# Three of eight channels of a long FIR filter moved to GpSimd, a pipelined gate MLP, and a store moved to another queue

## The chip, the cores and the metric

One Trainium2 chip, all 8 NeuronCores, one launch. Each core computes one half of the sequence of one of the four batch items (2048 of 4096 rows) and nothing is exchanged between cores. The metric is the device time in microseconds of the slowest core.

## The reference, cut to what matters

The layer is a layernorm, then attention (a delta rule with convolutions and gates) plus an FFN with FP4 rounding, both added to the input. The change touches the part that turns the value tensor `v` into two FIR outputs and fuses four streams with a gate:

```python
short = fir_conv(v_direct, fir_short_w)      # 3 taps per channel
long  = fir_conv(v_direct, fir_long_w)       # 63 taps per channel
# gate: W1 (1088 x 2048), exact gelu, W2 (2048 x 16), softmax with a floor
flat  = [stats(t).reshape(b, l, -1) for t in (short, long, delta, value)]
gate_in = jnp.concatenate([hidden] + flat, axis=-1)
hmid  = jax.nn.gelu(gate_in @ W1 + b1, approximate=False)
logits = (hmid @ W2 + b2).reshape(b, l, H, 4)
...
o = p[..., 0:1] * short + p[..., 1:2] * long + p[..., 2:3] * delta + p[..., 3:4] * v_direct
o = rms_norm(o, norm_w)
return o.reshape(B, L, H * DV) @ Wo
```

## The kernel before, in words

The kernel is written as phases with a barrier of all engines between them. A first phase makes q, k, v and spills them to DRAM, a second runs the delta rule (and, in its gaps, rounds the FFN weights), a third is the one that the change touches (called the fusion phase here, all code from `t4l = []` to the barrier), and the last two are the FFN. All data are fp32.

Instructions are put into one list per engine by a small class `Prog`, in program order. `P.ins` adds an instruction, `P.wait` a wait, `P.token(e)` gives a point of engine `e` that others can wait for. On VectorE (VectorE is DVE in the profile) every instruction is followed by a drain (L69 is the line that emits it). `ld` is a DMA issued by SyncE (SP), `st` one issued by GpSimd (POOL), unless `eng=` says otherwise.

The fusion phase runs over 8 windows (`ti`) of 256 rows. A window does, in a strict chain:

1. SyncE loads the window of `v` with 62 columns of history (`vwin`, 8 channel blocks `ci` of 128 channels each, channels on partitions) and `xnw`, the normalised input. It waits for the end of the window before.
2. VectorE runs the filters, channel block after channel block: `shrt` (L1210, then two taps L1214) and `lng` (L1218, then 62 taps L1222). Each tap is one `scalar_tensor_tensor` of 128x256 that multiplies a shifted slice of `vwin` by a weight per partition and adds the running sum, so one tap waits for the tap before. TensorE, ScalarE and GpSimd have no work then.
3. For each half `s` of 128 rows: TensorE transposes `shrt`, `lng`, `vwin` and ScalarE copies them out (L1239, L1244); VectorE makes the statistics (L1255 to L1278); TensorE transposes them (L1281), and the gate MLP runs over 16 column tiles `mi` of W1: eight matmuls over `xnw` (L1288) and one over the statistics (L1291) into bank psQ0, gelu on ScalarE into `hmid` (L1295), one matmul with W2 into psQ1 (L1299). There is one `hmid` and one bank, so tile `mi+1` starts only after tile `mi`'s W2 matmul. An fp32 matmul shows as two matmul instructions in the trace. Then softmax, the weighted sum, the norm, and the output projection Wo (L1360, L1372) with the residual added by VectorE (L1377) into `otm`, also called `y1t`.
4. GpSimd stores that to `y1_s` (the `st` after `ty1`), and VectorE and SyncE wait for the store to land before they go on.

GpSimd executes no arithmetic of this kernel: its work is the issue of DMAs.

## Time and profile before

| what | value |
|---|---|
| median of the runs of before | 18528.57 us (18521.07 to 18536.08) |
| the profiled execution's own time | 18486.08 us |
| its span, slowest core (core 3) | 18484.4 us |
| spans of all cores | 18403.2 to 18484.4 us |
| mean granted TensorE clock of the cores | 0.628 to 0.637 of full speed |
| busy: TensorE / VectorE / ScalarE / GpSimd | 8760.2 / 7990.6 / 985.1 / 561.2 us |

The profile follows one execution on the slowest core. Busy shares are averages over phases with different limits; what a change is worth in the fusion phase is read from the rows of that phase.

### The profile page before, as it was taken

How to read it: one execution, taken by the hardware profiler on the slowest of the kernel's cores; microseconds unless marked ns; L12 is line 12 of the kernel's file. 1: busy time of each engine (PE TensorE's matmuls, PEld its weight loads, DVE VectorE, ACT ScalarE, POOL GpSimd, SP SyncE). 2: the span in 40 equal slices, each digit the busy share in tenths (PEclk: the TensorE clock that was granted, in tenths of full speed). 3: DMA queues.
4: the chain of work that ended last, by engine and by line, in shares of the span. 5: the costliest groups of instructions: out<-in, count | busy, mean ns of one | idle time of the engine just before them, and what ended most of it. 6: DMA issues, size and time to landing. Idle time of an engine off the chain costs nothing.

```text
span 18484.4 us, 136997 instructions; the slowest of 8 cores (18403.2 to 18484.4 us)
## 1 busy us (share of the span) xinstructions
PE 8760.2 (47%) x42878; PEld 5035.2 (27%) x42878; DVE 7990.6 (43%) x15867; ACT 985.1 (5%) x3169; POOL 561.2 (3%) x1052
## 2 busy tenths in 40 slices
PE   4645555544545445555560231132123177776665
PEld 1222211333433333443340221122112133334222
DVE  3344444344343444333436446645654645553000
ACT  1111111000000000000000000000000000000000
POOL 0000000000000000000000000000000000001111
PEclk8767766555555555555555665566566577877666
DMA  1000000000000000000001000000000010000111
GB/s 49 20 20 26 25 25 25 17 23 19 16 19 15 26 22 21 19 20 21 20 16 38 10 12 6 7 12 6 9 10 12 6 36 30 21 21 28 57 55 59
DMA packets 279450, 417.17 MB, mean 23 GB/s; under 512 B 59430, under 2 KB 189414, under 8 KB 277642
## 3 DMA queue, kind: packets, MB, share of 16 engines
q1 hardware_dynamic: 132426, 200.62, 3.4%
q0 software_dynamic: 50688, 138.55, 2.1%
q10 hardware_dynamic: 95616, 69.25, 1.2%
q8 instruction: 349, 5.72, 0.1%
q14 instruction: 371, 3.04, 0.1%
HBM read 266.62 MB, written 141.62 MB: 22 GB/s over the span
## 4 chain that ended last, share of the span: by engine, by line
DVE 40%; PE 35%; issue 8%; DMA 6%; DVEq 3%; ACT 3%; ACTq 2%; POOL 1%; SPq 1%; POOLq 0%
DVE lng L1222 10%; PE psB L519 4%; PE psF L1523 3%; PE psQ L1288 3%; PE psW L1037 2%; DVEq L69 2%; DVE gqa L685 2%; PE psB L1523 2%; PE psB L961 2%; DVE gqa L682 1%; PE psQ L1372 1%; ACTq L62 1%; SPq L265 1%; DMA hqk<-hqT_s 1%; DVE upb L1050 1%
## 5 line engine op out<-in xcount | busy, mean ns | idle before, releaser
L1222 DVE SCALAR_TENSOR_TENSOR lng<-vwin,firw_l,lng 128x256 f32<-128x256 f32 x3968 | 1920.7, 484 | 307.6 <-issue 13.3
L1239 PE MATMUL psQ<-identt,shrt 128*128 128x128 f32 x128 | 27.5, 353 | 2522.7 <-DVEq L103 2506.2
L1239 PEld LDWEIGHTS psQ<-identt,shrt 128*128 128x128 f32 x128 | 18.2, 179 | 2539.4 <-issue 2539.4
L1288 PE MATMUL psQ<-xnw,w_t 128*128 128x128 f32 x4096 | 600.7, 307 | 8.3 <-ACTq L62 8.3
L1537 DVE TENSOR_TENSOR y<-y,psB 128x512 f32<-128x512 f32 x8 | 5.5, 687 | 1376.0 <-DMA y<-y_s 1047.2
L1523 PE MATMUL psF<-wdk,hqk 128*128 128x512 f32 x1056 | 591.4, 721 | 0.0
L1523 PE MATMUL psB<-wdk,hqk 128*128 128x512 f32 x352 | 319.9, 1063 | 571.1 <-DMA hqk<-hqT_s 446.9
L1037 PE MATMUL psW<-upb,PTt 128*32 128x256 f32 (+3 forms) x896 | 418.2, 565 | 339.0 <-DVEq L62 339.0
L900 PE MATMUL psW<-Lp,Up 32*32 32x32 f32 x4096 | 405.4, 237 | 364.4 <-DVEq L62 364.4
L1288 PEld LDWEIGHTS psQ<-xnw,w_t 128*128 128x128 f32 x4096 | 556.2, 218 | 12.5 <-issue 12.5
L519 PE MATMUL psB<-xnT,wk_t 128*128 128x512 f32 x1024 | 526.9, 680 | 60.5 <-DVEq L62 44.8
L1050 DVE SCALAR_TENSOR_TENSOR upb<-psW,lamcol,upb 32x256 f32<-32x256 f32 x448 | 215.9, 482 | 727.3 <-PE psW L1044 434.3
L900 PEld LDWEIGHTS psW<-Lp,Up 32*32 32x32 f32 x4096 | 384.3, 150 | 370.7 <-issue 370.7
L519 PE MATMUL psB<-xnT,wv_t 128*128 128x512 f32 x1024 | 467.2, 617 | 28.2 <-DVEq L62 28.2
L1458 PE MATMUL psB<-wgk,xq 128*128 128x512 f32 (+1 forms) x768 | 403.1, 691 | 163.5 <-DMA wuk<-wuT_s 117.3
L925 PE MATMUL psW<-Dst,i32t 32*32 32x32 f32 x4096 | 405.5, 237 | 98.9 <-DVEq L62 98.9
L1304 DVE TENSOR_TENSOR ptile<-b2t_t,psQ 128x16 f32<-128x16 f32 x16 | 2.7, 171 | 984.6 <-PE psQ L1299 984.6
L1458 PE MATMUL psF<-wgk,xq 128*128 128x512 f32 (+1 forms) x768 | 406.1, 696 | 46.2 <-ACTq L62 46.2
L925 PEld LDWEIGHTS psW<-Dst,i32t 32*32 32x32 f32 x4096 | 384.4, 150 | 105.6 <-issue 105.6
L450 PE MATMUL psT<-identt,xn_tm 128*128 128x128 f32 x256 | 69.6, 428 | 723.2 <-DVEq L62 689.8
L927 PE MATMUL psW<-Dst,Lp 32*32 32x32 f32 x4096 | 405.9, 236 | 0.0
L903 PE MATMUL psW<-Up,Lp 32*32 32x32 f32 x4096 | 405.9, 236 | 0.0
(387 smaller groups left out, 16394.7 us busy)
## 6 DMA issues: line engine op xcount, KB each, us to landing
wdk<-wdT_s SPq DMA_DIRECT2D x88, 512.0 KB
hqT_s<-hqbuf POOLq DMA_DIRECT2D x352, 64.0 KB, 1.9
hqk<-hqT_s POOLq DMA_DIRECT2D x352, 64.0 KB, 3.0
x_tm<-x SPq DMA_DIRECT2D x32, 512.0 KB
khat_s<-kbuf POOLq DMA_DIRECT2D x64, 256.0 KB, 2.7
v_s<-vbuf POOLq DMA_DIRECT2D x64, 256.0 KB, 2.3
kw<-khat_s SPq DMA_DIRECT2D x128, 128.0 KB
vw<-v_s SPq DMA_DIRECT2D x128, 128.0 KB
```

Source lines behind the costliest of these rows:

```text
L69: E.drain()
L519: TT(lambda E, wt=wt, ki=ki, mi=mi, pb=pb: E.matmul(psP[pb][:], wt[:, ki * 1024 + mi * 128: ki * 1024 + (mi + 1) * 128], xnT[:, ki * 512:( ...
L900: TT(lambda E, L_t=L_t, U_t=U_t, rb=rb, cb=cb: E.matmul(psW2[rb:rb + 32, cb:cb + 32], U_t, L_t, start=True, stop=True, tile_position=(rb, ...
L903: TT(lambda E, L_t=L_t, U_t=U_t, rb=rb, cb=cb: E.matmul(psW2[rb:rb + 32, 256 + cb:256 + cb + 32], L_t, U_t, start=True, stop=True, tile_po ...
L925: TT(lambda E, i_t=i_t, D_t=D_t, outap=outap, tp=tp: E.matmul(outap, i_t, D_t, start=True, stop=False, tile_position=tp))
L927: TT(lambda E, L_t=L_t, D_t=D_t, outap=outap, tp=tp: E.matmul(outap, L_t, D_t, start=False, stop=True, tile_position=tp), inc=(cc == 3 and ...
L1037: TT(lambda E, h=h, j=j, nk=nk: E.matmul(psW1[32 * (j % 4):32 * (j % 4) + 32, 0:256], PTt[0:nk, 0 * 256 + j * 32: 0 * 256 + j * 32 + 32], ...
L1050: V(lambda E, h=h, j=j: E.scalar_tensor_tensor(upb[32 * (j % 4):32 * (j % 4) + 32, (h * 2 + j // 4) * 256 + 0:(h * 2 + j // 4) * 256 + 256 ...
L1222: V(lambda E, ci=ci, base=base, j=j: E.scalar_tensor_tensor(lng[:, ci * 256:(ci + 1) * 256], vwin[:, base + j: base + 256 + j], firw_l[:, ...
L1288: TT(lambda E, mi=mi, ki=ki, s=s: E.matmul(psQ0[:, 0:128], w1_t[:, ki * 2048 + mi * 128: ki * 2048 + (mi + 1) * 128], xnw[:, ki * 256 + s ...
L1458: TT(lambda E, m=m, kc=kc, nsz=nsz, pr=pr: E.matmul(psF[pr * 2][:, 0:nsz], xq5[:, kc * 2048 + m * 128: kc * 2048 + (m + 1) * 128], wgk[:, ...
L1523: TT(lambda E, mm_=mm_, nn=nn, kc=kc, pb=pb: E.matmul(psF[mm_ * 2 + nn][:, 0:512], hqk[pb][:, mm_ * 128:(mm_ + 1) * 128], wdk[pb][:, nn * ...
```

## The change

It has three parts. (a) Of the 8 channel blocks of the long filter, the first three (`CPL = 3`) go to GpSimd. GpSimd has no fused multiply-add here: each tap is a `tensor_scalar` into a scratch tile `tmpP` and a `tensor_tensor` that adds it to `lng`, each with a drain. TensorE, SyncE and VectorE wait for both engines afterwards. VectorE keeps all eight short filters and five long ones. (b) The gate MLP gets three PSUM banks in turn, two `hmid` tiles, and W2's matmul of tile `mi-1` is placed behind W1's matmuls of tile `mi`; W2's matmuls count on a semaphore of their own, `w2s`. (c) The store to `y1_s` is issued by ScalarE instead of GpSimd.

```diff
-    for _ps in ("p5at0", "p5at1"):
+    for _ps in ("p5at0", "p5at1", "w2s"):
...
-    hmid = sb4("hmid", 128, 128)
+    hmid2 = [sb4("hmidA", 128, 128), sb4("hmidB", 128, 128)]
+    tmpP = sb4("tmpP", 128, 256)
...
+        CPL = 3
+        if ti == 0:
+            tflg = P.token("vector")
+            P.wait("gpsimd", tflg)
+        P.waits("gpsimd", tl4)
+        for ci in range(CPL):
+            base = ci * 318
+            P.ins("gpsimd", lambda E, ci=ci, base=base: (E.tensor_scalar(
+                lng[:, ci * 256:(ci + 1) * 256], vwin[:, base + 0: base + 256],
+                firw_l[:, ci * 63 + 0: ci * 63 + 1], None, op0=OP.mult), E.drain()))
+            for j in range(1, 63):
+                P.ins("gpsimd", lambda E, ci=ci, base=base, j=j: (E.tensor_scalar(
+                    tmpP[:], vwin[:, base + j: base + 256 + j],
+                    firw_l[:, ci * 63 + j: ci * 63 + j + 1], None, op0=OP.mult), E.drain()))
+                P.ins("gpsimd", lambda E, ci=ci: (E.tensor_tensor(
+                    lng[:, ci * 256:(ci + 1) * 256], lng[:, ci * 256:(ci + 1) * 256],
+                    tmpP[:], op=OP.add), E.drain()))
+        gfir = P.token("gpsimd")
         for ci in range(8):
...
+            if ci < CPL:
+                continue
             V(lambda E, ci=ci, base=base: E.tensor_scalar(
...
         tfir = P.token("vector")
-        P.wait("tensor", tfir)
-        P.wait("sync", tfir)
+        P.waits("tensor", [tfir, gfir])
+        P.waits("sync", [tfir, gfir])
+        P.waits("vector", [gfir])
...
-            for mi in range(16):
...
+            g_tok = {}
+            w1tok = {}
+            gbanks = [psQ0, psB0, psB1]
+            for mi in range(17):
+                if mi < 16:
+                    bank = gbanks[mi % 3]
+                    P.wait("tensor", g_tok.get(mi - 3))
+                    for ki in range(8):
+                        TT(lambda E, mi=mi, ki=ki, s=s, bank=bank: E.matmul(
+                            bank[:, 0:128], w1_t[:, ki * 2048 + mi * 128: ki * 2048 + (mi + 1) * 128],
+                            xnw[:, ki * 256 + s * 128: ki * 256 + s * 128 + 128], start=(ki == 0), stop=False))
+                    TT(lambda E, mi=mi, bank=bank: E.matmul(
+                        bank[:, 0:128], w1_t[0:64, 8 * 2048 + mi * 128: 8 * 2048 + (mi + 1) * 128],
+                        stF[0:64, 0:128], start=False, stop=True), inc=True)
+                    w1tok[mi] = ("tensor_t", P.cnt["tensor_t"])
+                if mi >= 1:
+                    mp = mi - 1
+                    P.wait("tensor", g_tok[mp])
+                    P.cnt["w2s"] += 1
+                    P.ins("tensor", lambda E, mp=mp: E.matmul(
+                        psQ1[:, 0:16], hmid2[mp % 2][:],
+                        w2_t[:, mp * 16:(mp + 1) * 16], start=(mp == 0), stop=(mp == 15)).then_inc(P.sem["w2s"], 1))
+                if mi < 16:
+                    P.wait("scalar", w1tok[mi])
+                    if mi >= 2:
+                        P.wait("scalar", ("w2s", P.cnt["w2s"]))
+                    P.ins("scalar", lambda E, mi=mi, bank=gbanks[mi % 3]: E.activation(
+                        hmid2[mi % 2][:], bank[:, 0:128], AF.Gelu,
+                        bias=b1c[:, mi:mi + 1], scale=1.0), inc=True)
+                    g_tok[mi] = ("scalar_t", P.cnt["scalar_t"])
+            P.wait("vector", ("w2s", P.cnt["w2s"]))
...
-            P.wait("gpsimd", ty1)
-            st(y1_s[T0 + s * 128: T0 + (s + 1) * 128, :], y1t[:])
-            P.wait("vector", ("gpsimd_d", P.cnt["gpsimd_d"]))
-            P.wait("sync", ("gpsimd_d", P.cnt["gpsimd_d"]))
+            P.wait("scalar", ty1)
+            tspill = st(y1_s[T0 + s * 128: T0 + (s + 1) * 128, :], y1t[:], eng="scalar")
+            P.wait("vector", tspill)
+            P.wait("sync", tspill)
```

GpSimd's order where the fusion phase begins, after the last stores of `delta_s`. Before, its next rows were the sixteen stores of `y_s` (the trace's name for `y1_s`); these are the first rows of the change:

```order
L268 DMA delta_s<-osb 128x256 [waits vector_t,gpsimd_d] x63
L1216 TENSOR_SCALAR lng<-vwin,firw_l 128x256 [waits sync_t,vector_t,scalar_t,tensor_t,gpsimd_t,sync_d]
L1220 TENSOR_SCALAR tmpP<-vwin,firw_l 128x256
L1223 TENSOR_TENSOR lng<-lng,tmpP 128x256
L1220 TENSOR_SCALAR tmpP<-vwin,firw_l 128x256
L1223 TENSOR_TENSOR lng<-lng,tmpP 128x256
```

A window has 3 rows of L1216 and 186 each of L1220 and L1223 on GpSimd, 375 in all; the first of each window waits for SyncE's loads (sync_d), and none waits for VectorE behind the first window.

TensorE in the gate MLP before, from its first tile (psQ is the name of psQ0 and psQ1 in these rows):

```order
L1281 MATMUL psQ<-identt,sq 64x128 [waits scalar_t,vector_t]
L1288 MATMUL psQ<-xnw,w_t 128x128 [waits scalar_t]
L1288 MATMUL psQ<-xnw,w_t 128x128 x7
L1291 MATMUL psQ<-stF,w_t 128x128
L1299 MATMUL psQ<-w_t,hmid 128x16 [waits scalar_t]
L1288 MATMUL psQ<-xnw,w_t 128x128 x8
```

and the same place now (psB is psB0 and psB1):

```order
L1303 MATMUL psQ<-identt,sq 64x128 [waits scalar_t,vector_t]
L1316 MATMUL psQ<-xnw,w_t 128x128 [waits scalar_t]
L1316 MATMUL psQ<-xnw,w_t 128x128 x7
L1319 MATMUL psQ<-stF,w_t 128x128
L1316 MATMUL psB<-xnw,w_t 128x128 x8
L1319 MATMUL psB<-stF,w_t 128x128
L1327 MATMUL psQ<-w_t,hmidA 128x16 [waits scalar_t]
L1316 MATMUL psB<-xnw,w_t 128x128 x8
```

Tile 1's W1 matmuls now stand ahead of tile 0's W2 matmul, and so on to the end, where W2 of tile 15 stands alone. On ScalarE the store stands behind the last copies of the output projection and ahead of the next half's copies:

```order
L1401 COPY onF<-psQ 128x128 [waits tensor_t]
L1401 COPY onF<-psQ 128x128 x3
L268 DMA y_s<-otm 128x1024 [waits vector_t,scalar_d]
L1266 COPY stm<-psQ 128x128 [waits tensor_t]
L1266 COPY stm<-psQ 128x128 x3
```

The copies of the next half's transposes have to wait until ScalarE has issued the store.

## Rows read from the trace of the kernel before

**Rows 1.** The page, chain that ended last: shares by engine, by line.

```profile
DVE 40%; PE 35%; issue 8%; DMA 6%; DVEq 3%; ACT 3%; ACTq 2%; POOL 1%; SPq 1%; POOLq 0%
DVE lng L1222 10%; PE psB L519 4%; PE psF L1523 3%; PE psQ L1288 3%; PE psW L1037 2%; DVEq L69 2%; DVE gqa L685 2%; PE psB L1523 2%; PE psB L961 2%; DVE gqa L682 1%; PE psQ L1372 1%; ACTq L62 1%; SPq L265 1%; DMA hqk<-hqT_s 1%; DVE upb L1050 1%
```

**Rows 2.** Busy time by stretch: fusion phase, one window's filters, one gate MLP.

```profile
core 3: us, PE busy (x) PEld busy (x) DVE busy (x) ACT busy (x) POOL busy (x), PEclk, DMA share, GB/s
9800.00:14950.00 5150.00, 1185.66 (x6160) 898.73 (x6160) 2831.44 (x6513) 280.48 (x929) 8.51 (x16) 0.60 0.03 11
10444.45:10737.50 293.05, 0.00 (x0) 0.00 (x0) 253.48 (x528) 0.00 (x0) 0.00 (x0) 0.50 0.00 0
10794.40:10855.00 60.60, 48.54 (x320) 43.54 (x320) 0.34 (x2) 7.18 (x17) 0.00 (x0) 0.87 0.00 1
```

**Rows 3.** Groups by line, whole fusion phase: busy, mean ns | idle before.

```profile
L1222 DVE SCALAR_TENSOR_TENSOR lng<-vwin,firw_l,lng 128x256 f32<-128x256 f32 x3968 | 1920.7, 484 | 307.6 <-issue 13.3
L1299 PE MATMUL psQ<-w_t,hmid 128*128 128x16 f32 x512 | 100.5, 272 | 182.9 <-ACTq L62 182.9
L1218 DVE TENSOR_SCALAR lng<-vwin,firw_l 128x256 f32<-128x256 f32 x64 | 22.6, 353 | 5.3 <-issue 0.4
L1295 ACT ACT_TABLE_LOAD x16 | 20.5, 1283 | 75.6 <-PE psQ L1291 75.6
```

**Rows 4.** Timeline, VectorE, one channel block of the filters and the next's start.

```profile
10444.45 0.35 DVE L1210 TENSOR_SCALAR shrt<-vwin,firw_s 128x256 f32<-128x256 f32 x1 [17.19 <-DMA xnw<-xnT_s]
10444.88 1.05 DVE L1214 SCALAR_TENSOR_TENSOR shrt<-vwin,firw_s,shrt 128x256 f32<-128x256 f32 x2
10446.01 0.35 DVE L1218 TENSOR_SCALAR lng<-vwin,firw_l 128x256 f32<-128x256 f32 x1
10446.44 34.57 DVE L1222 SCALAR_TENSOR_TENSOR lng<-vwin,firw_l,lng 128x256 f32<-128x256 f32 x62
10481.08 0.35 DVE L1210 TENSOR_SCALAR shrt<-vwin,firw_s 128x256 f32<-128x256 f32 x1
```

**Rows 5.** Timeline, TensorE, where the same window's transposes start.

```profile
10737.59 1.09 PE L1239 MATMUL psQ<-identt,shrt 128*128 128x128 f32 x4 [311.20 <-DVEq L103]
```

**Rows 6.** GpSimd's groups of this phase and of the program's start, by form.

```profile
L268 POOL DMA_DIRECT2D y_s<-otm x16 | 8.5, 532 | 5175.0 <-DVEq L103 5175.0
L190 POOL MEMSET const-float32-1.0<- 128x1 f32 x1 | 0.1, 99 | 0.0
```

**Rows 7.** Timeline, VectorE late in the phase before: a 128x256 TENSOR_TENSOR.

```profile
9700.55 0.42 DVE L1031 TENSOR_TENSOR GTt<-psB,ghm 128x256 f32<-128x256 f32 x1 [0.93 <-PE psB L1025]
```

**Rows 8.** Timeline, gate MLP: tiles 1 and 2, then tiles 4 and 5.

```profile
10801.30 3.76 PE L1288 MATMUL psQ<-xnw,w_t 128*128 128x128 f32 x16
...
10806.83 3.37 PE L1288 MATMUL psQ<-xnw,w_t 128*128 128x128 f32 x16
...
10814.75 2.03 PE L1288 MATMUL psQ<-xnw,w_t 128*128 128x128 f32 x16
10816.71 0.29 PEld L1291 LDWEIGHTS psQ<-stF,w_t 64*128 64x128 f32 x2
10816.71 0.48 PE L1291 MATMUL psQ<-stF,w_t 64*128 64x128 f32 x2
10817.30 0.37 ACT L1295 ACTIVATE hmid<-psQ,b1c_t 128x128 f32<-128x128 f32 x1 [2.92 <-PE psQ L1291]
10817.80 0.30 PEld L1299 LDWEIGHTS psQ<-w_t,hmid 128*128 128x128 f32 x2 [0.79 <-issue]
10817.83 0.37 PE L1299 MATMUL psQ<-w_t,hmid 128*128 128x16 f32 x2 [0.63 <-ACTq L62]
10818.02 1.87 PEld L1288 LDWEIGHTS psQ<-xnw,w_t 128*128 128x128 f32 x16
10818.05 2.03 PE L1288 MATMUL psQ<-xnw,w_t 128*128 128x128 f32 x16
```

**Rows 9.** Who waited for whom, fusion phase: us in total, times, longest.

```profile
DVE ptile L1304 <- PE psQ L1299: 984.6, 16, 62.0
```

**Rows 10.** Timeline around a store of y_s, between two windows.

```profile
10426.57 0.69 DVE L1377 TENSOR_TENSOR otm<-xtile,psQ 128x512 f32<-128x512 f32 x1 [7.46 <-PE psQ L1372]
10427.99 0.54 POOL L268 DMA_DIRECT2D y_s<-otm  x1 [163.08 <-DVEq L103]
10431.13 0.80 SPq L265 DMA_DIRECT2D vwin<-v_s  x2
```

More of the change, by code:

```diff
@@ L1284, in build_nc @@
             P.wait("tensor", ("scalar_t", P.cnt["scalar_t"]))
-            for mi in range(16):
-                for ki in range(8):
-                    TT(lambda E, mi=mi, ki=ki, s=s: E.matmul(
-                        psQ0[:, 0:128], w1_t[:, ki * 2048 + mi * 128: ki * 2048 + (mi + 1) * 128],
-                        xnw[:, ki * 256 + s * 128: ki * 256 + s * 128 + 128], start=(ki == 0), stop=False))
-                TT(lambda E, mi=mi: E.matmul(
-                    psQ0[:, 0:128], w1_t[0:64, 8 * 2048 + mi * 128: 8 * 2048 + (mi + 1) * 128],
-                    stF[0:64, 0:128], start=False, stop=True), inc=True)
-                P.wait("scalar", ("tensor_t", P.cnt["tensor_t"]))
-                P.ins("scalar", lambda E, mi=mi: E.activation(
-                    hmid[:], psQ0[:, 0:128], AF.Gelu,
-                    bias=b1c[:, mi:mi + 1], scale=1.0), inc=True)
-                P.wait("tensor", ("scalar_t", P.cnt["scalar_t"]))
-                TT(lambda E, mi=mi: E.matmul(
-                    psQ1[:, 0:16], hmid[:],
-                    w2_t[:, mi * 16:(mi + 1) * 16], start=(mi == 0), stop=(mi == 15)), inc=(mi == 15))
@@ L1302, in build_nc @@
-            P.wait("vector", ("tensor_t", P.cnt["tensor_t"]))
+            g_tok = {}
[28 more added lines that the diff above has]
+                    g_tok[mi] = ("scalar_t", P.cnt["scalar_t"])
```

## The prediction

> **What bounds the kernel now.** I read the chain that ended last first [rows 1]: the taps of the long filter (L1222, VectorE) are the largest single line of the whole program, 10% of the span, and the gate MLP's first matmuls (L1288) another 3%. Then the busy table by stretch [rows 2]: the fusion phase takes about 5150 us, and in one window's filter stretch of 293 us VectorE runs 528 instructions while TensorE, ScalarE and GpSimd run none. In the gate MLP's stretch of 60.6 us it is TensorE that works and VectorE that waits. So the phase is a chain in which one engine works at a time, and an edit is worth what it takes from the link it touches. Nothing outside this phase is changed.
>
> **Part (a), the filters.** A channel block of before takes 10481.08 - 10444.45 = 36.63 us [rows 4]: 1.56 us for the short filter (to 10446.01) and 35.07 for the long one. Eight make 293.0 us, and the transposes begin right behind, at 10737.59 [rows 5]. VectorE keeps 8 x 1.56 + 5 x 35.07 = 187.8 us a window. If GpSimd ended earlier than that, the stretch would lose 105.2 us, 842 us in 8 windows. That is the most that this part can give.
>
> GpSimd has 3 x (63 + 62) = 375 instructions in that time, so it stays under VectorE only below 0.50 us each, drain included, and under the stretch of before only below 293.0 / 375 = 0.78 us. The trace shows no arithmetic on this engine; its rows are DMA issues of 0.53 us and a 128x1 memset of 0.10 us [rows 6]. From below I bound it by VectorE's own durations: 0.353 us for a `tensor_scalar` and 0.42 us for a `tensor_tensor` of this shape [rows 3, 7], on average 0.39 us. From above I take twice the DMA issue row, 1.07 us, because two operands have to pass and each instruction is drained. I take the row of the engine itself, 0.53 us, which is also the one nearest the middle: 375 x 0.53 = 199 us a window.
>
> The second question is whether the two engines run beside each other. In 187.8 us VectorE does 326 taps of 0.484 us and 13 multiplications of 0.353 us, in all 162.4 us busy, and the rest is the gap of 0.074 us behind each [(307.6 - 13.3) / 3968, rows 3]. Nearly all are instructions with two inputs in SBUF, and GpSimd's read SBUF as well. No stretch of before has both engines computing, so the overlap is unknown too: from none at all (162.4 + 199 = 361 us, each one's gaps lying under the other's instruction) to complete (the longer of 187.8 and 375 x (0.53 + 0.074) = 227 us). I take turns, 361 us: both engines have instructions of half a microsecond and gaps of a seventh of that, so if they exclude each other at all there is hardly a free slot. The stretch then grows by 68.4 us a window, 547 us in all.
>
> A rule of the Trainium skill speaks for this choice (page SBUF — State Buffer, section Who interferes with whom): a VectorE instruction with two SBUF inputs contends with a GpSimd instruction that reads SBUF, since they share a port pair that is locked for a whole instruction. No row of before can show that; by that rule the sum is the 361 us above, and without it 227. Another of its pages (GPSIMD Engine Reference, section Performance versus the Vector engine) gives 4497 ns for a `tensor_tensor` of 2048 fp32, so an estimate of some 0.56 us for 256, and calls one-input work nearly line rate.
>
> The new waits (TensorE, SyncE, VectorE for GpSimd) hold back exactly what follows the filters: the transposes, the load of `dtm`, and the statistics. All wait for the later of the two engines, so there is no second cost. GpSimd itself has nothing else queued in the phase.
>
> **Part (b), the gate MLP.** In the steady state at the high clock (twice the rate of tile 1) a tile takes 10818.05 - 10814.75 = 3.30 us, at the low clock 10806.83 - 10801.30 = 5.53 us [rows 8]. Of the 3.30 us, sixteen matmul instructions of W1 take 1.96 us (0.1225 each), the two over the statistics 0.245 at the same pace, so W2 could start at 10816.96. It starts at 10817.83: 0.87 us in which TensorE waits for gelu. Now the next tile's W1 matmuls (2.2 us) stand there, gelu with its hand-overs (10817.19 to 10817.83, 0.64 us) ends beneath them even though it also waits for the W2 matmul before (0.2 us), and tile 15 alone still pays it. That is 15 x 0.87 = 13.1 us. ScalarE's table load of 1.28 us ahead of the first gelu stood on the path [rows 3] and now lies under tile 1, which at the low clock takes over 4 us. Together 14.4 us, 16 times: 230 us. VectorE's wait of 984.6 / 16 = 61.5 us [rows 9] should fall to 47. From below the idle time booked before W2 gives 182.9 x 15/16 = 171 us [rows 3] without the table load. The part of each loop at the low clock is about 14 us of time (10794 to 10808); if it stays as long, a little more of the work falls into it and the gain stays within 1 us a loop of this. I take 230.
>
> **Part (c), the store.** Between VectorE's last addition (ends 10427.26) and SyncE's first load (10431.13) pass 3.9 us [rows 10]. This is on the path once a window; in the first half the store hides under the next transposes. GpSimd's issue is 0.54 us of it. If ScalarE's issue and landing were half a microsecond quicker, that is 4 us in all; as much could be lost by ScalarE's copies behind the issue. I count 0 (bounds +-8).
>
> **The sum.** 547 - 230 + 0 = +317 us against the profiled execution, 18486 + 317 = 18803. Its time was 42.5 us under the median of the runs, so against the median it is 18529 + 317 = about 18850 us, 1.7% slower.
>
> **The rivals.**
>
> *Side by side.* GpSimd and VectorE do not hinder each other, and GpSimd needs 227 us a window. The stretch falls by 66 us, 8 x 66 = 528, with (b) 758 us less: 17770. At VectorE's own durations it would be 375 x (0.39 + 0.074) = 174 us, VectorE would end last at 187.8, and the gain would be 842 + 230: 17457. For it: the engines have separate queues, and part (a) has no order between them. Against: the reads of both, and two instructions per tap.
>
> *GpSimd is simply slow.* No exclusion is needed: a drained GpSimd instruction of 1.0 us makes 375 us a window, 82 more than before, 656 in all, less 230: +426, so 18955, slower by 2.3%. It decides from 0.78 us an instruction on. For it: the drain behind every one of two dependent instructions per tap, each a short one. Against: a DMA issue, its only regular row, takes 0.53. With turns on top (162 + 375 = 537) it would be 20250; I hold that to be a tail.
>
> *Part (b) gives nothing*, since the clock rises later or W2 queues behind W1: then the first case costs +547, 19076. The rows speak against it, since TensorE only gets denser.
>
> **How the numbers follow.** Turns or partial turns, within 18350 to 19500: 0.50, of it 0.27 slower by over 2% (above 18899), 0.21 within 2%, 0.02 faster. Side by side: 0.25, of it 0.22 faster by over 2%. GpSimd slow without exclusion: 0.17, of it 0.09 slower. Part (b) without effect: 0.08, of it 0.03 slower. That makes faster 0.24, within 2% 0.37, slower 0.39; 2% is about what a measurement of this kernel can tell from no change. The range reaches from 17800, where side by side at the taken duration lies, to 19500, which is GpSimd at about 0.7 us an instruction with full turns (162 + 262 = 424 us, +1048 - 230 = +818, 19350) and a little more; some 0.1 lies beyond either end. The first case's own range straddles the 2% line.
>
> **What would show it.** Taps of VectorE with a mean well above 484 ns while GpSimd works, and 484 after it has ended, mean turns; 484 throughout means side by side. GpSimd's last instruction against VectorE's in a window tells which ends the stretch, and the start of the transposes its length (361 forecast). In the gate MLP the idle time before W2 should be nearly gone and VectorE's wait about 47 us. The forecast is wrong if the taps stay at 484 ns, or if GpSimd's instructions take over 0.8 us by themselves.

## The result, and the profile after

The change is slower: 18926.23 us (median of 9 runs) against 18530.11 us (8 runs of before beside it), a ratio of 1.021 with a 95% interval of 1.0189 to 1.0231. The forecast was 18850 us, with 17800 to 19500 as its range. The slowdown is clear of the noise; whether it is more than 2% is not, since the interval lies on both sides of 1.02. A kernel on all 8 cores has a second, slower state in some of its executions, and all medians and ratios here are of executions outside it. The profiled execution took 18917.63 us, 432 us more than that of before. Its slowest core is core 6, and all rows of after below are that core's.

The page's chain that ended last, shares of the span by engine and by line:

```profile
PE 34%; DVE 28%; POOLq 14%; issue 8%; DMA 6%; ACT 2%; DVEq 2%; ACTq 2%; POOL 2%; SPq 1%
POOLq L1222 8%; POOLq L1225 6%; PE psB L519 4%; PE psF L1559 3%; PE psW L1037 2%; DVE gqa L685 2%; PE psB L1559 2%; PE psB L961 2%; PE psB L1316 2%; DVEq L69 1%; DVE gqa L682 1%; PE psQ L1408 1%; ACTq L62 1%; SPq L265 1%; DMA hqk<-hqT_s 1%
```

Where VectorE's taps stood first [rows 1], now GpSimd's two lines stand (L1222 and L1225 are where its multiplication and its addition end with their drains), 14% of the span. VectorE's taps are not among these lines at all. The filter stretch is bound by GpSimd.

The busy table by stretch: the time in which both engines filter, then the rest of the same window's stretch, up to just before the transposes:

```profile
core 6: us, PE busy (x) PEld busy (x) DVE busy (x) ACT busy (x) POOL busy (x), PEclk, DMA share, GB/s
10503.84:10734.64 230.80, 0.00 (x0) 0.00 (x0) 205.54 (x339) 0.00 (x0) 195.24 (x225) 0.50 0.00 0
10740.00:10881.00 141.00, 0.00 (x0) 0.00 (x0) 0.00 (x0) 0.00 (x0) 118.33 (x144) 0.50 0.00 0
```

VectorE runs its 339 instructions in the first part and none in the 141 us of the second: when VectorE ends, at 10734.64, GpSimd has some 150 of its 375 still to do. Both engines are busy for over 84% of the first part, 205.54 and 195.24 us out of 230.8, so for at least 170 us of it both are busy at once. The groups over the whole fusion phase, against those of before [rows 3]:

```profile
L1243 DVE SCALAR_TENSOR_TENSOR lng<-vwin,firw_l,lng 128x256 f32<-128x256 f32 x2480 | 1520.2, 613 | 185.1
L1220 POOL TENSOR_SCALAR tmpP<-vwin,firw_l 128x256 f32<-128x256 f32 x1488 | 1377.5, 926 | 252.5 <-issue 252.5
L1223 POOL TENSOR_TENSOR lng<-lng,tmpP 128x256 f32<-128x256 f32 x1488 | 1151.2, 774 | 219.0 <-issue 0.2
```

A tap pair on GpSimd costs 0.926 + 0.774 us and the gaps of 0.170 and 0.147 ahead of them (252.5 and 219.0 over 1488), in all 2.02 us. VectorE's tap is 613 ns instead of 484: it is hindered, by a quarter. GpSimd's own additions in this window, first up to VectorE's end and then behind it, with its multiplications behind it:

```profile
L1223 POOL TENSOR_TENSOR lng<-lng,tmpP 128x256 f32<-128x256 f32 x111 | 89.7, 808 | 16.3
L1223 POOL TENSOR_TENSOR lng<-lng,tmpP 128x256 f32<-128x256 f32 x75 | 54.2, 723 | 11.1
L1220 POOL TENSOR_SCALAR tmpP<-vwin,firw_l 128x256 f32<-128x256 f32 x74 | 68.4, 925 | 12.5 <-issue 12.5
```

Alone, GpSimd's multiplication takes as long as beside VectorE, and its addition 0.72 instead of 0.81 us. The timeline of the window's start, of a place where both engines work, and of the start of the transposes:

```profile
10503.84 0.35 DVE L1229 TENSOR_SCALAR shrt<-vwin,firw_s 128x256 f32<-128x256 f32 x1 [16.14 <-DMA xnw<-xnT_s]
10503.90 1.08 POOL L1216 TENSOR_SCALAR lng<-vwin,firw_l 128x256 f32<-128x256 f32 x1 [315.63 <-DMA xnw<-xnT_s]
...
10516.23 0.82 POOL L1223 TENSOR_TENSOR lng<-lng,tmpP 128x256 f32<-128x256 f32 x1
...
10882.48 1.09 PE L1261 MATMUL psQ<-identt,shrt 128*128 128x128 f32 x4 [395.64 <-POOLq L103]
```

The stretch from 10503.84 to 10882.48 is 378.6 us, against 293.1 before [rows 4, 5]. TensorE's idle time ahead of the transposes (395.64) is 17.0 us more than the stretch, since TensorE is also idle while the window loads; with this offset the waits of other runs give their stretches, to within 1 us. Over the 8 windows, the last row being that of before:

```profile
PE psQ L1261 <- POOLq L103: 3165.2, 8, 396.3
DVE ptile L1340 <- PE psQ L1327: 750.5, 16, 52.4
PE psQ L1239 <- DVEq L103: 2506.2, 16, 314.1
```

The first row has the windows at 395.7 us on average, so a stretch of 378.6 in each. The row of before has 16 waits, of which the 8 in the second halves are 1 us each, 8.3 in all; the change has these too, booked to VectorE. So the windows cost 3165.2 + 8.3 - 2506.2 = 667 us more. That is 83.4 us a window and not 378.6 - 293.1 = 85.5, because the window of [rows 4, 5] is one of before's short ones: four of its eight stretches are 293.1 us and four about 296, on average 294.6 (why they differ is not shown). The second row answers to [rows 9]: VectorE waits 46.9 us for the gate MLP instead of 61.5, 234 us less in all. 667 - 234 = 433, and the profiled executions differ by 432. The gate MLP itself, its first tiles and its end in the same window:

```profile
10939.47 3.75 PE L1316 MATMUL psQ<-xnw,w_t 128*128 128x128 f32 x16 [0.52 <-ACTq L62]
10943.87 2.67 PE L1316 MATMUL psB<-xnw,w_t 128*128 128x128 f32 x16
...
10947.13 2.03 PE L1316 MATMUL psB<-xnw,w_t 128*128 128x128 f32 x16
10949.51 0.40 PE L1327 MATMUL psQ<-w_t,hmidB 128*128 128x16 f32 x2
10949.75 2.03 PE L1316 MATMUL psQ<-xnw,w_t 128*128 128x128 f32 x16
...
10984.60 0.37 PE L1327 MATMUL psQ<-w_t,hmidB 128*128 128x16 f32 x2 [0.63 <-ACTq L62]
```

No W2 matmul waits but the last one. A tile takes 10949.75 - 10947.13 = 2.62 us at the high clock, against 3.30 [rows 8]. Tile 1 already runs mostly at the high clock (2.67 us for its sixteen instructions, against 3.76 then). The store, between two windows:

```profile
10487.01 0.69 DVE L1413 TENSOR_TENSOR otm<-xtile,psQ 128x512 f32<-128x512 f32 x1 [7.46 <-PE psQ L1408]
10487.95 0.33 ACTq L268 DMA_DIRECT2D y_s<-otm  x1
10490.83 0.80 SPq L265 DMA_DIRECT2D vwin<-v_s  x2
```

From the end of the last addition (10487.70) to SyncE's first load 3.13 us pass, 0.7 less than the 3.87 of [rows 10].

### The profile page after: what moved, and what is told of

It reads as the page before. It is cut to its first block, busy times and chain, and to the rows that moved or that the text cites. A ratio compares the mean times of both kernels' runs of the same rounds, so it can differ in the third digit from the quotient of the medians.

```text
span 18916.1 us, 140447 instructions; the slowest of 8 cores (18843.3 to 18916.1 us)
## 1 busy us (share of the span) xinstructions
PE 8736.1 (46%) x42878; PEld 5002.7 (26%) x42878; DVE 7607.5 (40%) x14355; ACT 983.9 (5%) x3169; POOL 3107.0 (16%) x4036
## 4 chain that ended last, share of the span: by engine, by line
PE 34%; DVE 28%; POOLq 14%; issue 8%; DMA 6%; ACT 2%; DVEq 2%; ACTq 2%; POOL 2%; SPq 1%
POOLq L1222 8%; POOLq L1225 6%; PE psB L519 4%; PE psF L1559 3%; PE psW L1037 2%; DVE gqa L685 2%; PE psB L1559 2%; PE psB L961 2%; PE psB L1316 2%; DVEq L69 1%; DVE gqa L682 1%; PE psQ L1408 1%; ACTq L62 1%; SPq L265 1%; DMA hqk<-hqT_s 1%
## 5 line engine op out<-in xcount | busy, mean ns | idle before, releaser
L1243 DVE SCALAR_TENSOR_TENSOR lng<-vwin,firw_l,lng 128x256 f32<-128x256 f32 x2480 | 1520.2, 613 | 185.1
L1261 PE MATMUL psQ<-identt,shrt 128*128 128x128 f32 x128 | 27.7, 356 | 3190.0 <-POOLq L103 3165.2
L1220 POOL TENSOR_SCALAR tmpP<-vwin,firw_l 128x256 f32<-128x256 f32 x1488 | 1377.5, 926 | 252.5 <-issue 252.5
L1223 POOL TENSOR_TENSOR lng<-lng,tmpP 128x256 f32<-128x256 f32 x1488 | 1151.2, 774 | 219.0 <-issue 0.2
L268 POOL DMA_DIRECT2D hqT_s<-hqbuf x352 | 187.9, 540 | 2189.3 <-ACTq L62 2180.3
## 6 DMA issues: line engine op xcount, KB each, us to landing
khat_s<-kbuf POOLq DMA_DIRECT2D x64, 256.0 KB, 2.6
v_s<-vbuf POOLq DMA_DIRECT2D x64, 256.0 KB, 2.3
```

The lines of the kernel that those rows point to most:

```text
L1220: P.ins("gpsimd", lambda E, ci=ci, base=base, j=j: (E.tensor_scalar(tmpP[:], vwin[:, base + j: base + 256 + j], firw_l[:, ci * 63 + j: ci ...
L1223: P.ins("gpsimd", lambda E, ci=ci: (E.tensor_tensor(lng[:, ci * 256:(ci + 1) * 256], lng[:, ci * 256:(ci + 1) * 256], tmpP[:], op=OP.add), ...
L1243: V(lambda E, ci=ci, base=base, j=j: E.scalar_tensor_tensor(lng[:, ci * 256:(ci + 1) * 256], vwin[:, base + j: base + 256 + j], firw_l[:, ...
```

## The experiments

Two theories stood against each other. Theory 1, the forecast's: GpSimd needs about 0.53 us an instruction and loses its time in turns with VectorE. Theory 2, a rival of the prediction that the profile after speaks for: GpSimd needs about 1 us an instruction by itself, and the hindrance is small. Runs of before differ from chip to chip (18395 to 18591 us), so each run is given as its ratio to the runs of before beside it.

| run | median us | ratio to before, 95% interval | filter stretch, mean, us | VectorE's tap, ns |
|---|---|---|---|---|
| before | 18530 | 1 | 295 | 484 |
| the change (3 blocks on GpSimd) | 18926 | 1.021 (1.0189 to 1.0231) | 379 | 613 |
| fir_only | 19236.5 | 1.0346 (1.0329 to 1.0364) | 379 | 612 |
| mlp_only | 18367.75 | 0.9886 (0.9854 to 0.9918) | 295 | 484 |
| store_only | 18537.85 | 0.9983 (0.9966 to 0.9999) | 295 | 484 |
| no_gpsimd_share | 18163.56 | 0.9888 (0.9851 to 0.9926) | 295 | 484 |
| share_of_one | 18083.74 | 0.9844 (0.9816 to 0.9871) | 282 | 536 |
| share_of_two | 18002.05 | 0.9787 (0.9745 to 0.9828) | 271 | 604 |
| diag_matmul_4 | 17042.81 | 0.9258 (0.924 to 0.9275) | 153 | 484 |

The other five have one or two runs and are told by their rows.

### Each part alone

Part (a) alone: the change with the gate MLP and the store of before.

```diff
-            g_tok = {}
...
+            for mi in range(16):
...
-            tspill = st(y1_s[T0 + s * 128: T0 + (s + 1) * 128, :], y1t[:], eng="scalar")
+            st(y1_s[T0 + s * 128: T0 + (s + 1) * 128, :], y1t[:])
```

> Part (a) alone: three channel blocks on GpSimd, gate MLP and store as before. The filter stretch of the change was about 378 us a window against 293 before, so both theories expect 8 x 85 = about +680 us, near 19210. If instead it is +630 (19160) or less, the parts do not simply add and the gate MLP's gain is less than 234 us. VectorE's taps should keep a mean near 613 ns while GpSimd works.

Measured: 645 us over before (19236.5 - 18591.15), the wait for GpSimd 3166.2 us and the taps 612 ns, as in the change. The waits make +668 us, which lies within the interval of the ratio (612 to 677 us). Part (b) alone is the mirror image, before with the new loop over `mi`:

```diff
-            for mi in range(16):
...
+            gbanks = [psQ0, psB0, psB1]
+            for mi in range(17):
```

> Part (b) alone. VectorE's wait for the gate MLP fell from 984.6 to 750.5 us in the change, so -234 us, near 18296. The rival that a denser TensorE loses clock would show here as a tile of more than 2.6 us or a gain under 150 us.

Measured: -223 us. VectorE's wait for the gate MLP in this run's profile is 823.9 us, 51.5 a loop. Over all runs with part (b) it is 742 to 824 us, and over the three without it 985 to 1016, so the gain is there in every run and its size varies. The granted clock goes with it. Two stretches of this run, inside its first and its second loop:

```profile
10262.00:10295.00 33.00, 33.00 (x214) 29.85 (x214) 0.00 (x0) 4.04 (x11) 0.00 (x0) 0.81 0.00 1
10422.00:10450.00 28.00, 28.00 (x215) 25.35 (x214) 0.00 (x0) 3.80 (x11) 0.00 (x0) 1.00 0.00 1
```

At a granted clock of 1.00 a tile takes 2.62 us and VectorE's wait is 46.3 us, at 0.81 they are 3.09 and 53.7. Twelve of this run's sixteen loops are of the second kind, and one of the change's clearly so. TensorE is busy all the time in both stretches; what sets it to 0.81, between the two levels, is not shown. Part (c) alone:

```diff
-            P.wait("gpsimd", ty1)
-            st(y1_s[T0 + s * 128: T0 + (s + 1) * 128, :], y1t[:])
...
+            P.wait("scalar", ty1)
+            tspill = st(y1_s[T0 + s * 128: T0 + (s + 1) * 128, :], y1t[:], eng="scalar")
```

> Part (c) alone. Between VectorE's last addition and SyncE's first load 3.9 us passed before and 3.1 in the change: 0.8 us in 8 windows is 6 us, within 10 us of 18530, not to be told from no change. A rival, ScalarE's copies held back by the issue, would make it slower by some us.

Measured: a ratio of 0.9983, which its interval separates from 1 only just; 2 to 63 us. The 0.7 us a window of the trace explain 6 of them, and the rest, if it is real, stays open. Together the parts give 3.46 - 1.14 - 0.17 = +2.15%, and the change measured +2.10%, a difference of 10 us: they add up.

The gate MLP and the store without GpSimd's share:

```diff
-        CPL = 3
...
-        gfir = P.token("gpsimd")
```

> Parts (b) and (c) without (a): all eight channel blocks stay on VectorE. Both theories: -234 - 6 us on before, near 18300; the filter stretch is 293 us again and the taps 484 ns. Together with the run of part (a) alone the three parts should add up to the change.

Measured: 0.9888, which is -208 us on 18530, near the expected -240. So two of the three edits are gains of about 1% together, and the third costs 3.5%.

### Does the overlap cost the time, or GpSimd by itself?

GpSimd begins when VectorE has ended:

```diff
         tfir = P.token("vector")
+        P.wait("gpsimd", tfir)
+        P.waits("gpsimd", tl4)
+        for ci in range(CPL):
...
+        gfir = P.token("gpsimd")
```

> The change, but GpSimd starts its three channel blocks only when VectorE has ended its share, so that nothing overlaps. Theory 1 (GpSimd is quick, about 0.53 us an instruction, and loses its time in turns with VectorE): its share then takes 200 to 227 us a window, the stretch 388 to 415, the time about 19000 to 19220. Theory 2 (GpSimd needs about 1 us an instruction by itself): its share takes 186 x 1.96 = 366 us a window, the stretch about 554, so +176 x 8 = +1410 on the change, near 20330; the multiplication stays at 925 ns and the addition shows 722 throughout, VectorE's taps 484.

Measured: 20397.35 us in its one run, against the 20330 of theory 2 and the 19000 to 19220 of theory 1. The groups of this run, and TensorE's wait for GpSimd in it (total, times, longest):

```profile
L1242 POOL TENSOR_SCALAR tmpP<-vwin,firw_l 128x256 f32<-128x256 f32 x1488 | 1375.0, 924 | 256.0 <-issue 256.0
L1229 DVE SCALAR_TENSOR_TENSOR lng<-vwin,firw_l,lng 128x256 f32<-128x256 f32 x2480 | 1200.2, 484 | 186.0 <-issue 0.2
L1245 POOL TENSOR_TENSOR lng<-lng,tmpP 128x256 f32<-128x256 f32 x1488 | 1074.9, 722 | 222.6 <-issue 5.3
```

```profile
PE psQ L1262 <- POOLq L103: 4598.1, 8, 576.1
```

This settles it. With nothing beside it GpSimd's pair costs 0.924 + 0.722 + 0.322 (gaps, 256.0 and 222.6 over 1488) = 1.968 us, so 186 pairs and the three first multiplications take 369 us, and the stretch is 4598.1 / 8 - 17.0 = 557.8 us, against 188 + 369 = 557. In the change the same work took 378.6. So the overlap cost GpSimd, and with it the time, 10 us a window; 369 of the 379 us are its own. Theory 1 is gone: it would have had to show 200 to 227 us.

### What the hindrance is

Two kernels have only one kind of GpSimd instruction. In the first, the additions are replaced by a second copy of the multiplication, in the second the multiplications by an addition of a fixed slice of `vwin`; the filter output of these three channel blocks is so not the reference's.

```diff
-                P.ins("gpsimd", lambda E, ci=ci: (E.tensor_tensor(
-                    lng[:, ci * 256:(ci + 1) * 256], lng[:, ci * 256:(ci + 1) * 256],
-                    tmpP[:], op=OP.add), E.drain()))
+                P.ins("gpsimd", lambda E, ci=ci, base=base, j=j: (E.tensor_scalar(
+                    tmpP[:], vwin[:, base + j: base + 256 + j],
+                    firw_l[:, ci * 63 + j: ci * 63 + j + 1], None, op0=OP.mult), E.drain()))
```

> The change with every addition on GpSimd replaced by a second copy of the multiplication before it; the sum of these three channel blocks is left out. It shows what one kind of GpSimd instruction does to VectorE. If an instruction with one input in SBUF hinders VectorE's two-input taps, their mean stays above 560 ns while GpSimd works; if only the two-input addition does, the taps are at 484 ns. GpSimd: 372 x (0.925 + 0.17) = 407 us a window, about 30 more than in the change, so near 19170.

```diff
-                P.ins("gpsimd", lambda E, ci=ci, base=base, j=j: (E.tensor_scalar(
-                    tmpP[:], vwin[:, base + j: base + 256 + j],
-                    firw_l[:, ci * 63 + j: ci * 63 + j + 1], None, op0=OP.mult), E.drain()))
+                P.ins("gpsimd", lambda E, ci=ci: (E.tensor_tensor(
+                    lng[:, ci * 256:(ci + 1) * 256], lng[:, ci * 256:(ci + 1) * 256],
+                    vwin[:, ci * 318: ci * 318 + 256], op=OP.add), E.drain()))
```

> The counterpart: every multiplication of GpSimd's taps replaced by an addition of a fixed slice of vwin to lng, so the weighting of these three channel blocks is left out. If only two-input instructions hinder each other, VectorE's taps go above the 613 ns of the change (to 700 or more), and the addition to over 800 ns while VectorE works. GpSimd: 372 x (0.77 + 0.15) = 342 us a window, 36 less than in the change, so near 18640.

The groups, multiplications only:

```profile
L1220 POOL TENSOR_SCALAR tmpP<-vwin,firw_l 128x256 f32<-128x256 f32 x1488 | 1427.3, 959 | 244.8 <-issue 244.8
L1243 DVE SCALAR_TENSOR_TENSOR lng<-vwin,firw_l,lng 128x256 f32<-128x256 f32 x2480 | 1273.9, 514 | 184.8 <-issue 0.2
```

and additions only:

```profile
L1243 DVE SCALAR_TENSOR_TENSOR lng<-vwin,firw_l,lng 128x256 f32<-128x256 f32 x2480 | 1879.7, 758 | 184.4
L1220 POOL TENSOR_TENSOR lng<-lng,vwin 128x256 f32<-128x256 f32 x1488 | 1036.0, 696 | 212.0 <-issue 0.2
```

The one-input multiplication lengthens VectorE's tap by 30 ns, the two-input addition by 274. The expectation for multiplications had 484 ns or more than 560, and 514 is neither: the hindrance by a one-input instruction is small but there. The one of over 700 ns for additions was met. In the second run the engines go in step: VectorE's tap with its gap is 758 + 74 = 832 ns, and GpSimd's addition with its gap 696 + 142 = 838. So there is one tap to one addition. But a tap loses 274 ns by it and not the 696 of the instruction beside it. The times were 19229.13 and 18562.01 us, one execution each that counts, against 18489.71 of before on that chip; both expectations (19170 and 18640) are within 1%.

In the change itself the taps are not alike. Single taps of its timeline, three in a row, of which the first lies beside the addition that starts at 10516.23 and the second beside the multiplication behind it:

```profile
10516.54 0.79 DVE L1243 SCALAR_TENSOR_TENSOR lng<-vwin,firw_l,lng 128x256 f32<-128x256 f32 x1
10517.40 0.57 DVE L1243 SCALAR_TENSOR_TENSOR lng<-vwin,firw_l,lng 128x256 f32<-128x256 f32 x1
10518.04 0.48 DVE L1243 SCALAR_TENSOR_TENSOR lng<-vwin,firw_l,lng 128x256 f32<-128x256 f32 x1
```

Three taps go to a pair on GpSimd (2.05 us while VectorE works), and this pattern repeats: 613 ns is the mean of some 785, 564 and 484.

The Trainium skill's rule that was weighed in the prediction (SBUF — State Buffer, Who interferes with whom) is borne out in what it names: a VectorE instruction with two SBUF inputs is hindered beside a GpSimd instruction that reads SBUF. That one of them is locked out for a whole instruction is not what these rows show: by that a tap and an addition would need 484 + 722 = 1206 ns together, and they take 838.

### What makes GpSimd slow

Half the columns in GpSimd's tap instructions; the other half of these three channel blocks is left out:

```diff
-                    tmpP[:], vwin[:, base + j: base + 256 + j],
+                    tmpP[:, 0:128], vwin[:, base + j: base + 128 + j],
...
-                    lng[:, ci * 256:(ci + 1) * 256], lng[:, ci * 256:(ci + 1) * 256],
-                    tmpP[:], op=OP.add), E.drain()))
+                    lng[:, ci * 256:ci * 256 + 128], lng[:, ci * 256:ci * 256 + 128],
+                    tmpP[:, 0:128], op=OP.add), E.drain()))
```

> The change with the tap instructions of GpSimd (multiplication and addition) on 128 of the 256 columns; the other half of these three channel blocks is left out. It parts the fixed cost of a GpSimd instruction from the cost per column. If the cost is all per column, 925 and 722 ns fall to about 460 and 360, the pair with its gaps to 1.15 us and the stretch to VectorE's 230. If most is fixed (the 925 ns of the multiplication, which has one input less, suggest a fixed part of its own), they fall to 700 and 450 at most, the pair stays near 1.45 us and the stretch near 270.

```profile
L1220 POOL TENSOR_SCALAR tmpP<-vwin,firw_l 128x128 f32<-128x128 f32 x1488 | 909.4, 611 | 252.4 <-issue 252.4
L1223 POOL TENSOR_TENSOR lng<-lng,tmpP 128x128 f32<-128x128 f32 x1488 | 687.8, 462 | 219.0 <-issue 0.2
L1243 DVE SCALAR_TENSOR_TENSOR lng<-vwin,firw_l,lng 128x256 f32<-128x256 f32 x2480 | 1508.4, 608 | 185.1 <-issue 0.2
```

These are means over the time with and without VectorE. Behind VectorE's end, in the window from 10494.06, GpSimd alone shows:

```profile
L1220 POOL TENSOR_SCALAR tmpP<-vwin,firw_l 128x128 f32<-128x128 f32 x25 | 15.1, 604 | 4.2 <-issue 4.2
L1223 POOL TENSOR_TENSOR lng<-lng,tmpP 128x128 f32<-128x128 f32 x26 | 11.8, 453 | 3.8
```

Neither guess: the pair with its gaps is 1.39 us, the stretch 262 us (the guesses were 1.15 and 1.45 us, 230 and 270), and the one run took 18082.8 us against 18489.71 of before. Alone it is (925 - 604) / 128 = 2.5 ns a column for the multiplication and (723 - 453) / 128 = 2.1 for the addition, so of 925 ns some 640 are per column and 283 fixed, of 723 540 and 183. The gaps of 0.170 and 0.147 do not change. VectorE's tap of before gives an upper bound for its cost of a column, 484 / 256 = 1.9 ns, with nothing fixed. VectorE's mean tap stays at 608 ns although each GpSimd instruction is a third shorter or more. That does not mean that a GpSimd instruction costs VectorE the same whatever its length. The stretch in which VectorE works, and two of its taps in a row:

```profile
10494.06:10720.46 226.40, 0.00 (x0) 0.00 (x0) 201.12 (x339) 0.00 (x0) 175.12 (x324) 0.50 0.00 0
```

```profile
10517.13 0.48 DVE L1243 SCALAR_TENSOR_TENSOR lng<-vwin,firw_l,lng 128x256 f32<-128x256 f32 x1
10517.69 0.74 DVE L1243 SCALAR_TENSOR_TENSOR lng<-vwin,firw_l,lng 128x256 f32<-128x256 f32 x1
```

VectorE's 339 instructions are busy for 162.3 us when nothing is beside them. In the change they lose 43 us to 111 pairs on GpSimd, 0.39 us a pair; here 39 us to 160 pairs, 0.24 us a pair. One tap in two is lengthened, by 0.26 us, where in the change it is two in three, by 0.30 and 0.08. The two means are alike because shorter instructions cost less each and come more often.

A constant in place of the weight per partition, which computes these three blocks with other weights:

```diff
-                    firw_l[:, ci * 63 + j: ci * 63 + j + 1], None, op0=OP.mult), E.drain()))
+                    0.5, None, op0=OP.mult), E.drain()))
```

> The change with the constant 0.5 in place of the weight per partition in GpSimd's multiplications; these three channel blocks are so computed with other weights. If reading the weight per partition is what makes the multiplication (925 ns) slower than the addition (722 ns), it falls below 722, to 400 to 500, the pair to about 1.55 us, the stretch to 290, the time to about 18200. If not, it stays at 925 and the time at 18930.

```profile
L1220 POOL TENSOR_SCALAR tmpP<-vwin 128x256 f32<-128x256 f32 x1488 | 1262.8, 849 | 236.3 <-issue 236.2
```

The weight per partition costs 77 ns of the 926. The multiplication stays slower than the addition (849 against 778 in this run), so the explanation by the weight was wrong for most of the difference. What the rest is stays open. VectorE's taps fall too, from 613 to 587 ns on average. The stretch is 363 us, 15.6 less than in the change, which would be 125 us in all; the time (18920.08 us, one run, on a chip whose before took 18489.71) does not show it.

### The balance, and another engine

One and two blocks instead of three:

```diff
-        CPL = 3
+        CPL = 1
```

> The change with one channel block on GpSimd instead of three. GpSimd needs 62 pairs of about 2.05 us, 128 us, and is done long before VectorE. VectorE has 8 x 1.56 + 7 x 35.07 = 258 us by itself; by theory 2 some 190 of its taps, those beside GpSimd, are longer by 0.13 us, 24 us more: stretch about 282, so -88 - 240 = near 18200. Theory 1 (full turns while both work) would lengthen each of those taps by a whole GpSimd instruction of 0.8 us: over 300 us, near or above 18350. If they did not hinder each other at all: 258, near 18010.

> The change with two channel blocks on GpSimd. GpSimd: 2 x 128 = 256 us. VectorE: 222.9 us by itself, with 388 taps longer by 0.13 us 273. Theory 2: both end at about the same time, stretch 270 to 275, -160 - 240 = near 18130, the best share there is. Theory 1: over 400 us, slower than before. No hindrance at all: 245, near 17910.

Waits of TensorE for the filters, the one-block run first, then the two-block run (16 each, of which 8 are 1 us each, in the second halves):

```profile
PE psQ L1261 <- DVEq L103: 2401.7, 16, 299.6
```

```profile
PE psQ L1261 <- DVEq L103: 2312.0, 16, 288.6
```

and the taps of the two-block run, as a group:

```profile
L1243 DVE SCALAR_TENSOR_TENSOR lng<-vwin,firw_l,lng 128x256 f32<-128x256 f32 x2976 | 1798.0, 604 | 222.4
```

The releaser is VectorE in both, so GpSimd is no longer the later one. (2401.7 - 8.3) / 8 - 17.0 = 282 and (2312.0 - 8.3) / 8 - 17.0 = 271 us: the expected 282 and 270 to 275. On 18530 the ratios are 18241 and 18135 us, against 18200 and 18130. Two blocks are the best share of these, and it gives about 1% over none (0.9787 against 0.9888, with intervals that do not meet). The hindrance eats half of it: without it VectorE would have ended at 222.9 us, and GpSimd at 246 (124 pairs of 1.968 us and two multiplications).

The last kernel uses the two engines that do nothing in the stretch, TensorE and ScalarE, instead of GpSimd. Four long filters go to TensorE, as a sum of 63 matmuls with diagonal weight matrices in one PSUM bank:

```diff
+        for ci in range(CPE):
...
+                P.wait("scalar", gdone.get(gi_ - NRG))
+                for j in js:
+                    slot = (gi_ % NRG) * GRP + (j - j0)
+                    P.ins("scalar", lambda E, slot=slot, ci=ci, j=j: E.activation(
+                        dgs(slot), ident[:], AF.Copy,
+                        scale=firw_l[:, ci * 63 + j: ci * 63 + j + 1]), inc=(j == js[-1]))
+                P.wait("tensor", ("scalar_t", P.cnt["scalar_t"]))
+                for j in js:
+                    slot = (gi_ % NRG) * GRP + (j - j0)
+                    TT(lambda E, slot=slot, base=base, j=j, bank=bank: E.matmul(
+                        bank[:, 0:256], dgs(slot),
+                        vwin[:, base + j: base + 256 + j], start=(j == 0), stop=(j == 62)), inc=(j == js[-1]))
```

> Parts (b) and (c), and four of the eight long filters on TensorE: ScalarE builds a 128x128 diagonal matrix of a tap's weights (copy of the identity with a scale per partition), TensorE multiplies the shifted slice of vwin by it and sums all 63 taps in a PSUM bank, ScalarE copies the result to lng. VectorE has 8 x 1.56 + 4 x 35.07 = 153 us. TensorE has 252 taps of two instructions, 0.45 us each at the high clock: 115 us, ScalarE 252 x 0.28 plus hand-overs, about 90. Theory 2 (what limited the change was GpSimd's own speed and the port it shares with VectorE): VectorE ends last with taps of 484 ns, stretch about 155 us, -138 x 8 - 240 = near 17170, and a little less as TensorE enters the gate MLP at the high clock. Rival: the hand-overs between ScalarE and TensorE bind and the stretch is over 200 us, above 17550.

```profile
10283.89 0.35 DVE L1252 TENSOR_SCALAR shrt<-vwin,firw_s 128x256 f32<-128x256 f32 x1 [16.25 <-DMA xnw<-xnT_s]
10285.32 6.35 PE L1237 MATMUL psQ<-vwin,sq 128*128 128x256 f32 x16 [18.54 <-ACTq L62]
...
10292.08 34.60 DVE L1266 SCALAR_TENSOR_TENSOR lng<-vwin,firw_l,lng 128x256 f32<-128x256 f32 x62
...
10400.69 3.62 PE L1237 MATMUL psB<-vwin,sq 128*128 128x256 f32 x16
10404.15 3.18 PE L1237 MATMUL psB<-vwin,xtile 128*128 128x256 f32 x14
10436.95 1.09 PE L1284 MATMUL psQ<-identt,shrt 128*128 128x128 f32 x4 [29.62 <-DVEq L103]
```

```profile
L1231 ACT ACTIVATE sq<-identt,firw_l 128x128 f32<-128x128 f32 x1024 | 327.2, 390 | 336.1 <-DMA xnw<-xnT_s 259.0 <-PE psQ L1237 29.8 <-PE psB L1237 26.8
```

The first fence is the timeline of one window, the second a group of the whole phase: ScalarE's diagonals, 390 ns each and not 280. The stretch is 10436.95 - 10283.89 = 153.1 us. VectorE takes 34.60 us for 62 taps as before [rows 4], unhindered; TensorE needs 3.46 us for 8 taps, 0.43 us each, at the high clock; all its 252 taps, from 10285.32 to 10407.33, take 122 us or 0.48 us each, with the low clock at the start and the hand-overs between the filters. It is done 30 us ahead of VectorE. The ratio of 0.9258 (0.924 to 0.9275) makes 17155 us of 18530, against an expected 17170. The expected gain from entering the gate MLP at the high clock did not come: VectorE's wait for it is 743.2 us, and 742.0 in no_gpsimd_share. This kernel beats both others: 7.4% under before, 9.3% under the change.

## Why the prediction was right or wrong

**The total and the direction were right, and the largest term was right for a wrong reason.** The forecast had the filter stretch at 361 us, and it is 378.6; +547 forecast, +667 measured from TensorE's waits. It reached this from 199 us of GpSimd and 162.4 of VectorE in full turns. Both halves failed. "I take the row of the engine itself, 0.53 us": the instructions take 0.924 and 0.722 us and 0.16 of gap, 0.98 us on average. The bounds of 0.39 and 1.07 us held, but the DMA issue row said nothing about arithmetic. "I take turns, 361 us": the engines are both busy for at least 170 of the 230.8 us, and in the change a pair on GpSimd costs VectorE 0.39 us, not its whole length. Two errors cancelled, and that the total came out is luck: GpSimd's own time is 369 us a window and not 199, 170 too little, and VectorE added 10 us to it and not 162, 152 too much; 361 is 18 under 378.6. By the prediction's own sign it was wrong: "if GpSimd's instructions take over 0.8 us by themselves". Its other sign, taps well above 484 ns, did come (613), but it could not tell full turns from a partial hindrance. The mechanism is that of the rival "GpSimd is simply slow", which was given 0.17, with 375 us, +656 and 18955: measured are 378.6 us, +645 from part (a) alone, and 18926.

**The threshold of 0.78 us an instruction was right.** It follows from 293 / 375 alone, and the run in which GpSimd works by itself is on the far side of it with 0.98.

**Who ends the stretch.** That all of TensorE, SyncE and VectorE wait for the later engine and nothing else is late next is right: the parts add up to within 10 us of the whole.

**Part (b)** was forecast at -230 us and VectorE's wait at 47 us; measured are -223 from the run alone, -234 from the waits, and 46.9 us. The steps inside are less exact. The two statistics matmuls were taken at 0.245 us, but the tile takes 2.62 us instead of 2.43, since from the start of the first of them to W2's start 0.42 us pass even with nothing to wait for; that makes 15 x 0.68 = 10.2 instead of 13.1 us. With the hidden table load 1.3 more. The rest of the 14.6 us, 3.1, is put down to the clock, which the prediction had counted at under 1 us: before, tile 2 began at the low clock some 12 us into the loop [rows 8], now tile 1 is already mostly at the high one, some 4 us in. In the run of part (b) alone the wait was 51.5 us, since the granted clock was 0.81 in most of its loops: what this part gives is not the same in each execution. The rival that (b) gives nothing is refuted.

**Part (c)** was counted as 0 within 8 us. The trace gives 6 us of gain, and the run alone 2 to 63.

**The rival "side by side"** with a gain is refuted not by contention but by GpSimd's speed: the engines do run side by side.

## What to carry to other kernels

Before work is moved to an engine that the profile never shows computing, divide the time that is free by the instructions that move: here 293 us over 375 instructions said 0.78 us each, and one look at that engine alone (0.98 us) would have decided it. A fused multiply-add that becomes two drained instructions on a slower engine is 3.5 times the cost of a tap (1.97 against 0.558 us), so the share that pays is small and gives 1%; the same stretch given to idle TensorE and ScalarE fell by half. An edit bundled with two gains can hide behind them: run each part alone.

## What the runs showed of the hardware that was not expected

- GpSimd's multiplication by a scalar, one input, takes longer than its addition of two tensors: 924 against 722 ns for 128x256 fp32, alone. By the columns it is 2.5 against 2.1 ns each, and the fixed part 283 against 183 ns. The prediction's estimate of 0.56 us for the addition was too low. The Trainium skill (GPSIMD Engine Reference, Engine selection) calls one-input work roughly line rate; the rows here do not show it.
- VectorE and GpSimd hinder each other for part of an instruction and not for a whole one: a tap loses 274 ns beside two-input additions and 30 ns beside one-input multiplications. A pair on GpSimd costs VectorE 0.39 us with 256 columns and 0.24 us with 128. The hindrance the other way is small: GpSimd's addition takes 0.81 instead of 0.72 us, its multiplication stays as it was.
- TensorE's granted clock was 0.81 in some gate MLP loops and 1.00 in others of the same run, with TensorE busy throughout; a tile took 3.09 instead of 2.62 us.
- Building a 128x128 diagonal on ScalarE and multiplying by it on TensorE makes a filter tap over 128x256 in 0.43 us at the high clock, 0.48 us over the whole share, less than VectorE's fused tap of 0.558 us with its gap.
